# Weight rounding, weight widening and mask terms of later layers done during layer 0's feed-forward

**Profile.** How to read it: one execution, slowest core, us unless ns; L and a number is a source line. 1 busy time by engine, 2 the same in 40 slices (tenths; PEclk the granted TensorE clock), 3 DMA queues, 4 the chain that set the end, 5 groups by cost and what they waited for, 6 DMA issues and landing times.

```text
span 3467.1 us, 64617 instructions
## 1 busy us (share of the span) xinstructions
PE 3067.3 (88%) x19423; PEld 2146.4 (62%) x19423; DVE 2686.3 (77%) x9951; ACT 2377.7 (69%) x7314; POOL 2038.8 (59%) x4023
## 2 busy tenths in 40 slices
PE   8999847956779999999999999999999998798784
PEld 5666524534446666666666676666666666675673
DVE  5666555429999999999999999999999953555334
ACT  6777611105789999999999999999999965242221
POOL 5666502435766777777777777777777733005216
PEclk9999967977889999999999999999999999899898
DMA  3310042450100000000000000000000000101898
GB/s 121 105 57 26 1 149 65 99 138 1 55 7 4 5 4 7 5 7 5 4 8 4 4 8 4 5 7 5 4 7 2 4 4 1 43 19 61 288 328 281
DMA packets 116816, 169.31 MB, mean 49 GB/s; under 512 B 11107, under 2 KB 95212, under 8 KB 116462
## 3 DMA queue, kind: packets, MB, share of 16 engines
q1 hardware_dynamic: 104054, 140.02, 12.2%
q0 software_dynamic: 12288, 25.18, 2.8%
q10 hardware_dynamic: 128, 0.00, 0.0%
HBM read 119.42 MB, written 45.74 MB: 48 GB/s over the span
## 4 chain that ended last, share of the span: by engine, by line
DVE 47%; PE 21%; issue 5%; ACT 5%; POOL 4%; DMA 3%; SPq 1%; POOLq 0%; DVEq 0%; ACTq 0%
DVE s_W L1249 9%; DVE s_W L1253 7%; DVE s_W L1235 5%; DVE s_W L1231 4%; DVE s_W L1240 4%; DVE s_W L1266 3%; PE ps L1430 2%; DVE s_st L195 2%; PE ps L1461 2%; PE ps L1408 1%; PE ps L835 1%; DVE s_W L230 1%; PE ps L1442 1%; PE ps L1451 1%; POOL expert_in L2457 1%
## 5 line engine op out<-in xcount | busy, mean ns | idle before, releaser
L1148 POOL TENSOR_SCALAR s_W<-s_W 128x256 f32<-128x256 f32 x512 | 601.6, 1175 | 64.7 <-ACT s_W L1329 17.1
L1249 DVE MATCH_REPLACE8 s_W<-s_W 128x256 f32<-128x256 f32 x1024 | 409.5, 406 | 0.0
L1442 PE MATMUL ps<-s_idf,s_W 128*128 128x128 f32 x2048 | 333.5, 286 | 60.4 <-ACT s_W L1346 59.5
L1253 DVE MAX8 s_W<-s_W 128x8 f32<-128x256 f32 x1024 | 379.1, 410 | 0.0
L1152 POOL TENSOR_TENSOR s_W<-s_W 128x256 f32<-128x256 f32 x512 | 365.6, 735 | 20.5
L1430 PE MATMUL ps<-s_W 64*128 64x256 f32 x2048 | 365.7, 434 | 12.1 <-DVE s_W L1611 6.1
L1442 PEld LDWEIGHTS ps<-s_idf,s_W 128*128 128x128 f32 x2048 | 228.5, 142 | 198.9 <-issue 141.4
L1363 ACT ACTIVATE s_W<-ps 128x512 f32<-128x512 f32 x512 | 308.7, 603 | 10.4 <-PE ps L1442 5.3
L1451 PE MATMUL ps<-s_W 128*64 128x256 f32 x2048 | 283.9, 399 | 34.3 <-ACT s_W L1363 28.3
L1355 ACT ACTIVATE s_W<-ps,s_W 128x256 f32<-128x256 f32 x512 | 237.6, 471 | 109.5 <-DVE s_W L1266 109.3
L1173 POOL TENSOR_SCALAR s_W<-s_W 128x256 f32<-128x256 f32 x512 | 248.7, 498 | 85.8 <-DVE s_W L1271 85.8
(11 more groups left out here) (395 smaller groups left out, 8086.8 us busy)
## 6 DMA issues: line engine op xcount, KB each, us to landing
s_RA<-in_L_expert SPq DMA_DIRECT2D x52, 514.0 KB, 5.2
s_W<-in_ctxT SPq DMA_DIRECT2D x64, 256.0 KB, 2.7
s_RC<-in_L_expert SPq DMA_DIRECT2D x26, 514.0 KB, 5.1
s_RC<-expert_in SPq DMA_DIRECT2D x78, 128.0 KB, 5.0
expert_out<-s_RC SPq DMA_DIRECT2D x78, 128.0 KB, 5.0
expert_in<-s_W SPq DMA_DIRECT2D x5, 1152.0 KB, 5.9
s_W<-in_ctx SPq DMA_DIRECT2D x16, 256.0 KB, 3.1
s_RB<-in_F1T SPq DMA_DIRECT2D x8, 512.0 KB, 3.9
```

The lines of the kernel that those rows point to most:

```text
L1148: at.append(g.did(g.e.tensor_scalar(cm[:, h, :], sc[:, h, :], sm[:, 48 + 8 * h + 7:48 + 8 * h + 8], NEG, ALU.is_lt, ALU.mult)))
L1249: cut_at.append(v.did(v.e.match_replace(out=cut[:, h, :], in_to_replace=m8[rnd][h], in_values=cut[:, h, :], imm_value=-3e38)))
L1253: i = v.e.max(m8[rnd + 1][h], cut[:, h, :])
L1442: i = tr(bank[:, 256 * kc + 128 * h:256 * kc + 128 * h + 128], ee[:, h, 128 * kc:128 * kc + 128], c.idf[:])
```

**Old kernel.**

- median of 3 runs: 3474.11 us (3471.16 to 3474.94)
- the profiled execution: 3468.89 us, span 3467.1 us, mean granted TensorE clock 0.951
- busy: PE, DVE, ACT, POOL: 88%, 77%, 69%, 59% of the span
- layer 0 attention, feed-forward: 0 to 433, 433 to 751 us
- layers 1 and 2 interleaved: 751 to 2960 us
- layer 3: 2960 to 3467 us

**Task.**

```python
# layer 0 feed-forward: 8 experts, each takes its 512 best rows
top_vals, token_idx = top_k((x @ Wg.T).T, 512)
xg = x[token_idx]
h = silu(xg @ W1) * (xg @ W3)
out = zeros.at[token_idx].add((h @ W2) * softmax(top_vals))
# layer 1 attention: masked, then the 32 largest of 256 scores kept
scores = where(mask, q * inv_temp @ k / sqrt(64), -inf)
full = softmax(scores); sparse = full * (scores >= top_k(scores, 32)[-1])
attn = sparse / (sum(sparse) + 1e-8)
# layer 1 feed-forward: weights rounded to -1, 0, 1 times their mean magnitude
scale = 1 / clip(mean(abs(w)), 1e-5)
wq = clip(round(w * scale), -1, 1) / scale
# layer 2 feed-forward: weights stored as 8-bit floats
out = xq @ (weight.astype(x.dtype) * weight_scale).T + bias
```

**Patch.** The work of `q.one`, `widen` and most of `c1.mask` moves from P into F's expert loop. `q.one` and `widen` are gone from P, and so are the raw weights' loads there.

- In rounds 4, 5 and 6 of the loop DVE does the three weights: `magnitude` in chunk 1, `scale` ahead of the outputs, the rounding after the next indices. PE adds the magnitudes (one column) between two experts. SP loads raw weight 0 ahead of the loop, weights 1 and 2 behind the loads of experts 6 and 7, each when the rounding before has left the buffer. The three rounded weights lie in the place of the scores until SP copies them to `RB`, 1.5 MB, after the sixth expert's outputs.
- In round 7 DVE does the mask, now on 16 partitions, and `widen` in three parts. Mask terms go to DRAM, and P reads them from there with three small transfers; there the DVE step `c1.mask` keeps one 128x8 multiply and stands first.
- At the end of A the last Newton rounds go to POOL's queue behind the barrier, ahead of the clearing.
- Ahead of the loop, DVE makes expert 0's indices after half of expert 1's `ones` and ahead of its `blocks`.
- Layer 2's attention weights (4 MB) are loaded at item 4 in SP's order, without a wait for the roundings.

```diff
@@ Layer0Attention, out @@
-            if b % 4 == 3:
+            if b % 4 == 3 and b + 1 < B:
                 c.newton(g, 1, b // 4, 2 * b - 6, 2 * b + 2)
@@ Layer0Experts, sync @@
         load_cross(c, sp, 1)
+        def raw(i):
+            sp.wait_ge(sig("f_qd"), i)
+            src = a[("gT", "uT", "dT")[i]].rearrange("(k p) n -> p k n", p=128)
+            sp.e.dma_start(self.raw.rearrange("p (k n) -> p k n", k=src.shape[1]), src).then_inc(sig("f_qr"), 16)
+        raw(0)
+        sp.e.dma_start(self.mk[0:16, :], a["mask"]).then_inc(sig("f_mk"), 16)
...
         for e in range(2, 8):
             self.load_expert(sp, e)
+            if e >= 6:
+                raw(e - 5)
+        sp.wait_ge(sig("f_dnp"), 14)
+        sp.wait_ge(sig("f_qd"), 3)
+        sp.e.dma_start(c.RB[:, 0:3072], self.scT[:, 0:3072]).then_inc(sig("f_qw"), 16)
+        sp.wait_ge(sig("f_mkw"), 2)
+        sp.e.dma_start(c.mask_d, self.mq[0:16, :]).then_inc(sig("f_qw"), 16)
+        sp.e.dma_start(c.tiny_d, self.mt[0:16, 2:3]).then_inc(sig("f_qw"), 16)
+        sp.wait_ge(sig("f_qw"), 48)
@@ Layer0Experts, gpsimd @@
+        c.newton(g, 1, 3, 24, 32)
+        c.clear(g, 0)
@@ Layer0Experts, tensor: end of hidden(e) @@
+            if e in (4, 5, 6):
+                p.wait_ge(sig("f_qs"), e - 3)
+                mm(ps[:, 7, 0:1], c.onf[:], c.means[:, e - 4, 0:1], start=True, stop=True).then_inc(sig("f_qm"), 1)
@@ Layer0Experts, vector @@
+        def magnitude(i):
+            v.wait_ge(sig("f_qr"), 16 * (i + 1))
+            v.e.tensor_reduce(c.means[:, i, 0:1], self.raw, AX.X, ALU.add, apply_absolute_value=True).then_inc(sig("f_qs"), 1)
+
+        def scale(i):
+            raw, u = self.raw, c.means[:, i, :]
+            v.wait_ge(sig("f_qm"), i + 1)
+            done(ts(u[:, 1:2], ps[:, 7, 0:1], 1.0 / (1024 * D), 1e-5, ALU.mult, ALU.max))
+            done(v.e.reciprocal(u[:, 2:3], u[:, 1:2]))
+            v.did(v.e.reciprocal(u[:, 3:4], u[:, 2:3]))
+            done(ts(raw, raw, u[:, 2:3], MAGIC, ALU.mult, ALU.add))
+            v.did(ts(raw, raw, MAGIC, 1.0, ALU.subtract, ALU.min))
...
         blocks(0)
+        ones(1, 0)
+        ones(1, 1)
+        chosen(0)
         blocks(1)
-        for part in range(4):
-            ones(1, part)
-        chosen(0)
+        ones(1, 2)
+        ones(1, 3)
         chosen(1)
...
                     ones(e + 2, hc)
+                if hc == 1 and e in (4, 5, 6):
+                    magnitude(e - 4)
+                if e == 7 and hc == 0:
+                    mask()
+                if e == 7 and hc > 0:
+                    widen(hc - 1)
+            if e in (4, 5, 6):
+                scale(e - 4)
...
             if e + 2 < 8:
                 chosen(e + 2)
+            if e in (4, 5, 6):
+                v.settle()
+                ts(self.rounded[e - 4].bitcast(BF16), self.raw, -1.0, None, ALU.max).then_inc(sig("f_qd"), 1)
+                v.wait_ge(sig("f_qd"), e - 3)
@@ CrossAttention, sync_small and vector: mask @@
-                sp.e.dma_start(self.mu[row:row + 1, :],
-                               a["mask"].rearrange("(o b) s -> o (b s)", o=1)).then_inc(sig("small"), 16)
+                sp.e.dma_start(self.mb[row:row + 1, :],
+                               self.c.mask_d.rearrange("(o b) s -> o (b s)", o=1)).then_inc(sig("small"), 16)
+            sp.e.dma_start(self.epsb, self.c.tiny_d.rearrange("b o -> o b").broadcast_to([128, B])).then_inc(sig("small"), 16)
...
+            v.wait_ge(sig("small"), 80)
+            v.e.tensor_scalar(self.inv, self.inv, 0.125, None, ALU.mult).then_inc(sig("inv"), 1)
@@ TIMES @@
-           "q.one": 5.1},
...
-            "f2.begin": 3, "f2.norm": 21.89, "f2.scale": 24, "f2.round": 24.46, "f2.round2": 24.81, "f2.out": 30.35,
-            "q.one": 5.1},
+            "f2.norm": 21.89, "f2.scale": 24, "f2.round": 24.46, "f2.round2": 24.81, "f2.out": 30.35},
...
-           "q.load": -10, "q.done": 20},
+           "weights": 4},
```

More of the change, by code:

```diff
@@ L599, in __init__ @@
         self.XG = w.many(2, 4, D)
+        self.raw, self.w8 = w(2048), w(512, dt=U8)
+        self.mk, self.mq, self.mt = w(S, dt=U8), w(S, dt=BF16), w(3)
+        self.rounded = [self.scT[:, 1024 * i:1024 * i + 1024] for i in range(3)]
         self.XGT = w2.many(2, 2, 512)
@@ L980, in chosen, with mask, widen @@
             tt(ix, wx, bv[:, :, 3], ALU.add).then_inc(sig("f_ix"), 1)
+        def mask():
+            mk, mt = self.mk[0:16, :], self.mt[0:16, :]
+            v.wait_ge(sig("f_mk"), 32)
+            ts(self.mq[0:16, :], mk, -NEG, NEG, ALU.mult, ALU.add).then_inc(sig("f_mkw"), 1)
+            done(v.e.tensor_reduce(mt[:, 0:1], mk, AX.X, ALU.max))
+            done(v.e.reciprocal(mt[:, 1:2], mt[:, 0:1]))
+            v.e.scalar_tensor_tensor(out=mt[:, 2:3], in0=mt[:, 0:1], scalar=1e-8, in1=mt[:, 1:2], op0=ALU.mult,
+                                     op1=ALU.mult).then_inc(sig("f_mkw"), 1)
+        def widen(part):
+            wi, wh, wt = (self.raw[:, 512 * i:512 * i + 512].bitcast(I32) for i in range(3))
+            if part == 0:
+                done(v.e.tensor_copy(wi, self.w8))
+                done(ts(wh, wi, 127, 20, ALU.bitwise_and, ALU.logical_shift_left))
+            elif part == 1:
+                v.did(ts(wh.bitcast(F32), wh.bitcast(F32), float(2.0 ** 120), None, ALU.mult))
+                done(ts(wt, wi, 128, 24, ALU.bitwise_and, ALU.logical_shift_left))
+            else:
+                done(v.e.tensor_tensor(wh, wh, wt, ALU.bitwise_or))
+                v.did(v.e.tensor_copy(c.wide[:].rearrange("p k n -> p (k n)"), wh.bitcast(F32)))
+        def magnitude(i):
[9 more added lines that the diff above has]
+            v.did(ts(raw, raw, MAGIC, 1.0, ALU.subtract, ALU.min))
         v.did(tt(self.QU, hi.rearrange("p (n q) -> p n q", q=1).broadcast_to([128, 8 * NT, 4]),
@@ L1372, in scalar @@
         if first:
-            return {**both, p + "mask": mask, p + "scores": scores_first, p + "best": best, p + "keep": keep,
+            return {**both, p + "scores": scores_first, p + "best": best, p + "keep": keep,
                     p + "scale": scale}
@@ L1386, in enter @@
             return self.M[name]
-        def mask(_):
-            t.wait_ge(sig("tiny"), 1)
-            mm(enter((P, "mask"))[:, 0:16], c.onf[0:1, :], self.tiny[0:1, :], start=True,
-               stop=True).then_inc(sig("tinyp"), 1)
         def turn_x(b):
@@ L1728, in steps @@
         batches = [((b,), 16 * b + AFTER) for b in range(B)]
-        steps = {"f2." + name: batches for name in ("norm", "scale", "round", "round2", "turn", "out")}
-        return {**steps, "f2.begin": [((0,), 0)]}
+        return {"f2." + name: batches for name in ("norm", "scale", "round", "round2", "turn", "out")}
     def tenants(self, name, args):
@@ L1866 @@
 TIMES = {
-    "pe": {"late": 0, "c1.turn_x": -3.56, "c1.mask": -3.5, "c1.qk": -1.45, "c1.scores": -0.03, "c1.turn": 4.09,
[1 row of a table added]
            "c1.values": 4.1, "c1.pv": 5.76, "c1.project": 6.56,
@@ L1931, in sync @@
         self.f2.sync_begin(sp)
-        walk(self.order["sp"], {**self.a1.sync(sp), **self.a2.sync(sp), **self.weights.sync(sp), "reload": reload,
+        walk(self.order["sp"], {**self.a1.sync(sp), **self.a2.sync(sp), "reload": reload, "weights": lambda _: load_cross(c, sp, 2),
                                 "late": late})
@@ L2716, in gpsimd @@
             c.barrier(g, 1)
-            c.clear(g, 0)
             F.gpsimd(g)
```

130 lines of the change are left out of this document (33 added, 97 removed), and 8 rows, old and new, of tables (EARLIER, TIMES).

**Predicted.** DVE alone was taken to bound P's fill, DVE and PE together its steady state. Terms -3.4 - 3.4 - 8.1 - 27.7 + 1 + 2.7 = -38.9 off the 3474.1 median gave 3435.2 us, range 3424 to 3452.

**Effect.** New time over old: 0.9882, so faster.

The changed kernel takes 3433.64 us (median of 4 runs, 3430.02 to 3438.51) against 3474.53 us for the kernel before: a ratio of 0.9882, 95% interval [0.9865, 0.9899]. The forecast was 3435.2 in a range of 3424 to 3452. One term was 2.4 us too high and one 1.5 too low, and stretches that the change doesn't touch moved by up to 2.5.

What follows compares the result with a forecast made beforehand.

Steps and rivals of the forecast that it cites:

- The barrier, -3.4: After layer 0's attention: Newton steps behind the barrier let DVE, PE and SP start 3.4 us earlier, POOL's set-up hidden.
- First gather, -3.4: Ahead of the expert loop: less DVE work before expert 0's index sum brings its gather 3.4 us earlier.
- Mask, -8.1: Start of P: with mask row and sums read from DRAM, PE's first query and key matmul starts 8.1 us earlier.
- DVE's work in the fill, -27.7 and +1: Early P: removing the widening and three roundings from DVE's queue saves 27.7 us, with 1 us given back.
- the +1 given back: Fill of P: allowance of 1 us for catch-up time that other engines lose; bounds 0 and 10.
- The loop, +2.7 for POOL: Expert loop: DVE's rounding delays POOL's scatter in two rounds followed by a gather, 2 x 1.37, costing 2.7 us.
- Rival 2: Expert loop: the rounding does not hold up POOL's scatter descriptors, so 2.7 us falls away; 3432.5 us, chance 0.3.
- The raw weights' landing, 0 (rival 1 for 12.2): Expert loop rounds 5 and 6: forecast no cost from raw-weight transfers; the alternative was late landing, +12.2 us, chance 0.13.
- rival 1: Rounds 5 and 6: raw weights land late and delay DVE's reduction, +12.2 us in total, 3447.4 us; chance 0.13.
- the sign that was named for rival 1: Expert loop: DVE waits for the raw weights' transfer in rounds 5 or 6.
- Rivals 3 and 4: In P: PE or ACT paces the fill, 3461.9, chance 0.06; new 0.3 us wait per item, 3512, chance 0.04.
- the sign named for rival 3: Fill of P: DVE waits for PE or POOL.

Runs made afterwards that it cites:

- the kernel with pads in the steady state: Nine idle 128x2048 reductions on DVE at items 105, 110 and 115 of phase P, added to the changed kernel; 3451.87 us (0.9941 of the kernel before).
- the old order: Changed kernel with expert 0's indices again made after both experts' blocks and all of expert 1's one-hot tiles; first gather 3.50 us later than in the changed kernel.
- the kernel with two buffers: Changed kernel plus a second raw-weight buffer, weight 1 loaded ahead of the expert loop and weight 2 a round earlier; round after the first rounding 23.50 us.

**Why the prediction was right, and where not.**

- *The barrier, -3.4:* 3.28 in the ledger, and 3.49 to the gather when the steps were put back. Right, and POOL's set-up was indeed hidden. (The clearing was behind the barrier before, too; only the Newton steps moved.)
- *First gather, -3.4:* 3.33, and 3.35 from the copy to the gather when undone. Right.
- *Mask, -8.1:* 7.91 from the start of P to PE's first L1470. DVE's wait for the first scores became 8.9 instead of 6.6, since DVE now has no mask steps to do in it; it lies behind the same PE step, as was said. This term and the widening below have no run of their own; they are read from the two timelines.
- *DVE's work in the fill, -27.7 and +1:* the four stretches went out almost whole: 4.27 and 22.46 in the ledger, together 26.7 of 27.69, by the 13th reciprocal. The mis-sized term is the +1 given back: at the 59th reciprocal it was 27.7 less the 25.2 that were left, 2.5. The timelines show where it went: from the 1st to the 59th reciprocal DVE stood idle 14.55 us before, 3.3 of them inside the three roundings' stretches, and 13.47 after, so its other idle time grew by 2.2. Most of that is one new wait, 1.7 for PE at layer 1's first feed-forward tile (L1633); in other kernels POOL's blend (L1330) adds to it. The +1 came from the pace of five items between two roundings. That those items could keep the pace because PE and POOL caught up during the roundings fits, but was not tested. The size is uncertain as well: a second execution of the changed kernel had a fill 1.8 us longer.
- *The loop, +2.7 for POOL:* this step failed. The rounding cost the scatter 0.09 in each of the two rounds, not 1.37. The row it was taken from was POOL's computing pair under DVE's two scalings and its rounding, and the prediction did not ask which of scatter and rounding would start first; a scatter that had begun 0.37 earlier was hardly held up. The rule that was weighed there, from the Trainium skill's "SBUF — State Buffer", section "SBUF: two separate sides", also says that whichever starts first gets the ports; by it the 2.7 needs the rounding to come first. Rival 2, given 0.3, was the right one, by an accident of 0.37 us: with the rounding first, the scatter takes 0.7 more and each round 0.6.
- *The raw weights' landing, 0 (rival 1 for 12.2):* it cost 0.5. The transfer took 9.1 us rather than the 8 of the forecast or the 15.0 of the earlier trace rows; DVE stood ready and waited 1.98, and half a microsecond of it reached the next scatter; in other executions it was 0.3 to 1.2. So the sign that was named for rival 1 did appear, in both rounds, at a small part of its price.
- *Rivals 3 and 4:* DVE remained the full engine in the fill, though the sign named for rival 3, a wait for PE there, appeared with 1.7 us; and the items of the steady state kept their pace: the shift stays at -38.1 from the 59th to the 251st reciprocal, within 0.15. No new wait per item arose.

So -3.3 - 3.3 + 0.3 - 7.9 - 25.2 = -39.4 (the 0.3 is what the loop cost from the first gather to P) for what the change touches, against -38.9 predicted: 2.4 too much was charged for the loop, 1.5 too little for the fill, and 0.4 too much was counted for the other terms. The stretches that nothing touched moved by +2.2 and -0.8 before the loop, and by +1.3 and -2.4 behind the 59th reciprocal, and cancel to 0.3. From the first gather to P the nine other kernels with the rounding in its place took from 0.5 us less to 1.7 more than the kernel before, so the loop's 0.3 is no exact price either.

**What to carry to other kernels.**

Where one engine is full in a stretch and its rows show no waits, work taken out of its queue comes off the end almost one to one, and a short idle operation put in its place measures the price directly; what is given back shows in the waits that are new, and a pace measured right behind a pause may not foretell it. Work moved into another loop is free only in its place: five small instructions earlier, the same rounding cost 0.6 us a round. And small issues that stand in a queue ahead of the first transfer that a stage waits for are on the path: 3.8 us for eight of them here.

**What the runs showed of the hardware.**

The fill of phase P is not the same from kernel to kernel, with the same instructions in it: from the first to the 59th reciprocal it took 384.8 to 390.3 us in the ten kernels without pads there. DVE's busy time in it was the same within 1.5 us (373.8 to 375.2), and its idle time was not: 10.9 us in the shortest (the kernel with pads in the steady state), 13.5 in the changed kernel, 15.8 with Newton put back. Beside the 6.6 us for layer 2's scores, which all of them have, its waits for PE, POOL and ACT came to 0.3, 2.9 and 4.9 us in these three.

The granted TensorE clock in the fill lies between its two levels and moves as well: 0.80 from 770 to 800 us in the changed kernel, 0.73 with Newton put back and 0.67 with the old order, 1.00 from 1100 on in the changed kernel. But the kernel with two buffers had 0.77 there and a fill of 387.0, so the clock of that stretch alone doesn't order them. Over the whole fill it was 0.92 in the shortest and 0.89 in the three longest, with 0.89 to 0.91 between; which of clock and waits sets the other was not settled.

An indirect transfer's issue on POOL was held up by a DVE rounding that had begun before it (2.35 us against 1.62) and hardly by one that began 0.37 us later (1.71).
